# GpSimd's gathers in a graph layer: a loop with copied indices against straight code, and three or four gathers in flight

## The diff under test

GpSimd's program in the graph layer is written out as straight code: the waits compare with constants in place of loop-dependent values, the column of indices of a gather is read from `srcT` itself, and the copies into `idx` with their semaphores are gone, here and in `expand`. The semaphore steps that paced the loop (`s_paced`) are gone too. A gather waits for the fourth gather before it in place of the third. The group's wait for `s_P` stands where it stood, and the values from `room` are loaded once for eight groups as before.

```diff
-AHEAD = 3
+AHEAD = 4
...
             def ahead(j):
                 if j >= AHEAD:
                     e.wait_ge(s_row[(j - AHEAD) % ROWS], 16 * ((j - AHEAD) // ROWS + 1))
-                e.indirect_dma_start(rows[:, j * H:(j + 1) * H], None, d.feat, bass.IndirectOffsetOnAxis(ap=idx[:, j:j + 1], axis=0)).then_inc(s_row[j % ROWS], 16)
+                e.indirect_dma_start(rows[:, j * H:(j + 1) * H], None, d.feat, bass.IndirectOffsetOnAxis(ap=srcT[:, j:j + 1], axis=0)).then_inc(s_row[j % ROWS], 16)
...
-                    for q in range(EG + 1):
-                        e.tensor_copy(idx[:, q * GB:(q + 1) * GB], srcT[:, q * GB:(q + 1) * GB]).then_inc(s_list, 1)
                     e.wait_ge(s_feat, 16 * NT2)
-                    e.wait_ge(s_list, EG + 1)
...
         @blk.gpsimd
         def _(e):
-            ch = Chain(e, s_pool)
             regs, room_held = ([e.alloc_register(f"{n}{q}") for q in range(IB)] for n in ("room", "room_held"))
-            last = NBLK // (IB * GB) - 1
-
-            def list_in(group, q):
-                ch.add(e.tensor_copy(idx[:, q * GB:(q + 1) * GB], srcT[:, bass.ds(group * GB, GB)]))
-
-            def landed(i, n):
-
-                e.wait_ge(s_row[n % ROWS], i * (IB * GB // ROWS * 16) + (n // ROWS + 1) * 16)
-                e.sem_inc(s_paced, 1)
-
-            def blocks(i):
-                e.load(regs, room[0:1, bass.ds(i * IB, IB)])
-                free = at_least_one(e, regs, room_held)
-                for q in range(0 if later(i) else EG, IB):
-                    if later(i) or q >= RB // GB:
-
-                        e.wait_ge(s_P, free[q])
-                        e.sem_inc(s_turn, 1)
-                    if later(i) or q > EG:
-                        ch.wait()
-                    if q < IB - 1 or not isinstance(i, int) or i < last:
-                        list_in(i * IB + q + 1, (q + 1) % IB)
-                    else:
-                        e.sem_inc(s_turn, 1)
-                    for u in range(GB):
-                        at = (q * GB + u) % RB
-                        landed(i, q * GB + u - AHEAD)
-                        e.indirect_dma_start(rows[:, at * H:(at + 1) * H], None, d.feat, bass.IndirectOffsetOnAxis(ap=idx[:, q * GB + u:q * GB + u + 1], axis=0)).then_inc(s_row[at % ROWS], 16)
...
-            blocks(0)
-            with e.Fori(1, last) as i:
-                ch.base, ch.n = IB * i - EG, 0
-                blocks(i)
-            ch.base, ch.n = IB * last - EG, 0
-            blocks(last)
+
+            def blocks(group):
+
+                if group % IB == 0 or group == EG:
+                    i = group // IB
+                    e.load(regs, room[0:1, i * IB:(i + 1) * IB])
+                    at_least_one(e, regs, room_held)
+                if group >= RB // GB:
+                    e.wait_ge(s_P, room_held[group % IB])
+                    e.sem_inc(s_turn, 1)
+                for j in range(group * GB, (group + 1) * GB):
+                    e.wait_ge(s_row[(j - AHEAD) % ROWS], 16 * ((j - AHEAD) // ROWS + 1))
+                    e.indirect_dma_start(rows[:, j % RB * H:(j % RB + 1) * H], None, d.feat, bass.IndirectOffsetOnAxis(ap=srcT[:, j:j + 1], axis=0)).then_inc(s_row[j % ROWS], 16)
+            for group in range(EG, NBLK // GB):
+                blocks(group)
```

More of the change, by code:

```diff
@@ L647, in _, with expand @@
                 src_columns(q)
-def expand(nc, d, wcd, halfs, win_n, ident, tables, wend, pairs, jcol, wcol, spread, dstS, wgtS, coefS, s_got, s_feat, srcT, idx, rows, s_row):
+def expand(nc, d, wcd, halfs, win_n, ident, tables, wend, pairs, jcol, wcol, spread, dstS, wgtS, coefS, s_got, s_feat, srcT, rows, s_row):
     from contextlib import ExitStack
@@ L699, in expand @@
         s_js, s_cz, s_ctl = sem("js"), sem("ctl_ready"), sem("ctl")
-        s_near, s_list = sem("near_st"), sem("lists")
+        s_near = sem("near_st")
         s_lst = [sem(f"late_st{k}") for k in range(DL)]
@@ L965, in _, with graph_layer @@
             e.tensor_scalar(ident[:, :], ident_i[:, :], 0.0, None, ALU.is_equal)
-def graph_layer(nc, d, a, ctl, pairs, room, wend, srcT, dstS, wgtS, coefS, ident, wb, lw, hb, gw, s_w, logit, choice, mean, rstd, idx, rows, s_row):
+def graph_layer(nc, d, a, ctl, pairs, room, wend, srcT, dstS, wgtS, coefS, ident, wb, lw, hb, gw, s_w, logit, choice, mean, rstd, rows, s_row):
     from contextlib import ExitStack
@@ L1002, in graph_layer @@
         s_in = sem("rows_in")
-        s_pool, s_turn, s_paced, s_zr, s_node = sem("pool"), sem("pool_turn"), sem("pool_paced"), sem("zero"), sem("node")
+        s_turn, s_zr, s_node = sem("pool_turn"), sem("zero"), sem("node")
         s_late = [sem(f"late{k}") for k in range(len(CHUNK))]
@@ L1995, in gnn @@
         srcT = sb("srcT", [P, NBLK], I32)
-        idx = sb("idx", [P, IB * GB], I32)
         rows = sb("rows", [P, RB * H])
@@ L2013, in gnn @@
             coefS = sb("coefS", [P, NEAR * CS * B])
-            expand(nc, d, wcd, halfs, win_n, ident, tables, wend, pairs, jcol, wcol, spread, dstS, wgtS, coefS, got, s_feat, srcT, idx, rows, s_row)
+            expand(nc, d, wcd, halfs, win_n, ident, tables, wend, pairs, jcol, wcol, spread, dstS, wgtS, coefS, got, s_feat, srcT, rows, s_row)
         wb, lw, hb, gw = sb("wb", [P, HC, B, H]), sb("lw", [P, HC, H]), sb("hb", [P, H]), sb("gw", [P, HC, X])
-        graph_layer(nc, d, a, ctl, pairs, room, wend, srcT, dstS, wgtS, coefS, ident, wb, lw, hb, gw, s_w, logit, choice, mean, rstd, idx, rows, s_row)
+        graph_layer(nc, d, a, ctl, pairs, room, wend, srcT, dstS, wgtS, coefS, ident, wb, lw, hb, gw, s_w, logit, choice, mean, rstd, rows, s_row)
 def program(nc, a, out):
```

## What the kernel has to compute

```
w_full = jnp.einsum('rb,bdo->rdo', w_comp, weight)     # 16 types from 8 bases
x_rel = jnp.einsum('nd,rdo->rno', feat, w_full)
msg = x_rel[etypes, src] * norm
agg = jax.ops.segment_sum(msg, dst, num_segments=N)
out = relu(agg + h_bias + feat @ loop_weight)
x = x + out
...
x = x + ffn(layernorm(x))                              # top 2 of 16 experts
```

## Where the time went without the edit

| | before |
|---|---|
| time, median of 3 (lowest to highest) | 3662.63 us (3657.27 to 3668.96) |
| the profiled execution: time, span | 3660.8 us, 3658.9 us |
| mean granted TensorE clock | 0.796 |
| TensorE (PE) busy | 2371.2 us, 65% |
| GpSimd (POOL) busy | 1807.3 us, 49% |
| VectorE (DVE) busy | 965.4 us, 26% |
| ScalarE (ACT) busy | 660.6 us, 18% |
| queue of GpSimd's gathers, share of 16 DMA engines | 23.0% |

### Its profile

One profiled execution on the slowest core, in us unless ns is written; L12 is line 12 of the kernel. 1 busy time (PEld: TensorE's weight loads), 2 busy tenths in 40 slices (PEclk: granted clock), 3 DMA queues, 4 the chain that ended last, 5 costly groups with the idle time before them and its releaser, 6 DMA issues. The chain is left out here.

```text
span 3658.9 us, 43421 instructions
## 1 busy us (share of the span) xinstructions
PE 2371.2 (65%) x11549; PEld 1890.1 (52%) x11550; DVE 965.4 (26%) x2172; ACT 660.6 (18%) x1539; POOL 1807.3 (49%) x2000
## 2 busy tenths in 40 slices
PE   2556775576774564656756464736546546899997
PEld 1445654465663453545545343525324324899986
DVE  6431221111230221222211211212111116333337
ACT  3321121121121111111111011000000003222336
POOL 1453444544444445555555645564664650455545
PEclk9778887787887776878787677767766658999998
DMA  6342222322222223322233323232332335322226
GB/s 200 92 128 62 72 78 74 89 77 72 83 72 72 72 75 100 86 77 82 84 95 88 97 74 101 73 96 67 98 93 64 93 83 194 123 70 69 70 70 235
DMA packets 146270, 338.66 MB, mean 93 GB/s; under 512 B 36674, under 2 KB 56290, under 8 KB 146051
## 3 DMA queue, kind: packets, MB, share of 16 engines
q0 software_dynamic: 89296, 245.33, 23.0%
q1 hardware_dynamic: 39311, 59.54, 4.8%
q10 hardware_dynamic: 17588, 32.88, 2.8%
HBM read 292.84 MB, written 47.97 MB: 93 GB/s over the span
## 5 line engine op out<-in xcount | busy, mean ns | idle before, releaser
L1069 POOL DMA_INDIRECT rows<-feat,idx x1540 | 1462.3, 950 | 554.7 <-issue 517.8
L1278 PE MATMUL psW<-rows,S 128*128 x3920 | 1119.6, 438 | 576.0 <-issue 481.1
L1278 PEld LDWEIGHTS psW<-rows,S 128*128 128x128 f32 x3920 | 815.7, 217 | 874.3 <-issue 768.5
L1150 DVE TENSOR_TENSOR S<-psHere,coefS 128x896 f32<-128x896 f32 x280 | 300.4, 1089 | 2136.0 <-PE psW L1278 1097.4
L1338 ACT COPY z<-psW 128x512 f32<-128x512 f32 x196 | 114.6, 585 | 1935.3 <-remote 1050.2
L1045 POOL COPY idx<-srcT 128x14 int32 (+1 forms) x109 | 21.4, 197 | 767.7 <-PE psW L1278 621.0
L1244 PE MATMUL psG<-wb,zT 128*128 128x256 f32 (+1 forms) x1600 | 374.8, 392 | 33.0 <-issue 24.6
L1244 PEld LDWEIGHTS psG<-wb,zT 128*128 128x128 f32 (+1 forms) x1600 | 311.2, 195 | 89.8 <-issue 30.6
L1231 PE MATMUL psZ<-ident,z 128*128 128x128 f32 x784 | 153.9, 352 | 115.0 <-issue 75.9
L1729 PE MATMUL psH<-xT,w1x 128*128 128x128 f32 x1840 | 226.5, 277 | 0.2
L1729 PEld LDWEIGHTS psH<-xT,w1x 128*128 128x128 f32 x1840 | 216.1, 193 | 2.0 <-issue 1.9
(11 more groups left out here) (284 smaller groups left out, 1634.0 us busy)
## 6 DMA issues: line engine op xcount, KB each, us to landing
rows<-feat,idx POOLq DMA_INDIRECT x1568
g<-expert_rows SPq DMA_DIRECT2D x24, 512.0 KB, 5.4
w1s<-in_L_ffn_w SPq DMA_DIRECT2D x8, 1024.0 KB, 10.0
w2s<-in_L_ffn_w SPq DMA_DIRECT2D x16, 512.0 KB, 10.1
feat<-rows SPq DMA_DIRECT2D x24, 256.0 KB, 3.0
fts<-feat ACTq DMA_DIRECT2D x24, 256.0 KB
h<-in_x ACTq DMA_DIRECT2D x24, 256.0 KB
y_rows<-y ACTq DMA_DIRECT2D x24, 256.0 KB
```

Of the source, the lines that this page charges most:

```text
L1069: e.indirect_dma_start(rows[:, at * H:(at + 1) * H], None, d.feat, bass.IndirectOffsetOnAxis(ap=idx[:, q * GB + u:q * GB + u + 1], axis=0) ...
L1150: e.tensor_tensor(S[h0 + h][:, :].rearrange("p (s b n) -> p s b n", s=U, b=B), both[:, h * U:(h + 1) * U, :].unsqueeze(2).to_broadcast([P, ...
L1278: last = e.matmul(psW[:, bass.ds(bank[u], H)], S[h][:, u * ZC:(u + 1) * ZC], rows[:, bass.ds(slot[u], H)], start=False, stop=True, skip_gr ...
```

## Timing with the edit

The edit cost 1.5% of the run time.

The kernel became slower: 3705.84 us (median of 10, 3695.07 to 3725.00) against 3659.95 us (median of 10, 3620.09 to 3676.05) of the kernel before, a ratio of 1.0146 with a 95% interval of 1.0111 to 1.0182: clear of the noise, and less than 2%. The profiled execution took 3699.18 us, its span is 3697.1 us and the mean granted TensorE clock 0.786.

What follows compares the result with a forecast made beforehand. GpSimd's fixed gather pace, with a ring full for long stretches waiting on TensorE, was taken to bound the graph layer. Savings of 44 and 39 us, some 83 us, half counted as 41 us, gave 3622 us, between 3550 and 3695.

Steps and rivals of the forecast that it cites:

- The gather's own pace stays: GpSimd, graph layer: 950 ns per gather plus a 0.30 us gap stay unchanged, 1540 of them making 1925 of 2804 us.
- GpSimd becomes some 83 us faster: GpSimd, graph layer: 44 us from dropped index copies plus 39 us from shorter gaps before gathers.
- Half of that, 41 us, comes off the end: Kernel's end: half of GpSimd's 83 us counts, as it waits about a quarter of the stage and room waits partly lengthen.
- A fourth gather in flight helps: Gaps before GpSimd's gathers: with the loop gone too, about half of 78 us of landing waits and loop pauses goes, 39 us.
- No copy of indices helps: GpSimd after waits for room: 58 copies at 0.75 us each go, 44 us off the handover from TensorE.
- The counter-case: TensorE, graph layer: its 705.9 us of unexplained gaps lengthen by a tenth, 71 us against 41, to 3693 us; slower: chance 0.24.

## Afterwards

### Why the prediction was wrong

The forecast was 3622 us, some 41 us faster, with 3695 as the upper end; measured were 3706 us, 46 us slower. The main cause: the change took almost the last slack out of GpSimd's stream of gathers, and while gathers are issued back to back, every 1.25 us, TensorE loses its speed. It then steps through its instructions at about 0.70 us each, waiting for nothing that the profile shows, and the ring that GpSimd fills empties later. The gaps of this kind ahead of the weight loads of the edge products grew from 768.5 to 806.6 us, by 38 us, and the span of the profiled execution by 38 us.

- *The gather's own pace stays.* Right: 950 ns before, 947 ns after, with the same 0.30 us of gap.
- *GpSimd becomes some 83 us faster.* Right in kind, too small: its gathers, gaps and copies fell by 129 us, from 2038 to 1910 us.
- *Half of that, 41 us, comes off the end.* This is the step that failed. Nothing came off: GpSimd's waits for a free place in the ring rose by 178 us, from 768 to 946 us, and the time from the first gather to the last became 50 us longer. I took TensorE's pace as given, and it depends on GpSimd's.
- *A fourth gather in flight helps.* Wrong in sign. With that alone the kernel took 2.95% more (2.27 to 3.64%). A gather's landing is seen by SyncE 2.78 us (median) after its start, so that at 1.25 us between starts only 2.2 are in flight, and a limit of three binds only where a landing is later than 3.75 us, as 4% of the landings were in the kernel before (of those that SyncE counted at once). These few waits were slack: of the distances between two gathers 79 lay between 1.35 and 3 us before, 26 with the fourth gather alone, 3 after the whole change.
- *No copy of indices helps.* Wrong in sign as well: straight code without copies and with three in flight took 0.68% more (0.30 to 1.06%).
- *The counter-case: straight code and a deeper queue lengthen TensorE's unexplained gaps, to 3693 us.* Right in direction, with too low a chance, and half right in cause. The gaps grew, and other engines' late releases with them (ScalarE's from 1050 to 1325 us). But the straight code has no part in it that can be seen: with the loop written out and everything else kept, the ratio to the kernel before was 1.0001 (0.9963 to 1.0040). The Trainium skill, page "Runtime: NRT & Kernel Launch", section "Instruction fetch mechanics", says that a taken branch to a target outside the two pages held stalls an engine's fetching, one reason why kernels prefer to be unrolled. For GpSimd's loop of 112 gathers this run shows no such gain.

That the spacing of the gathers sets TensorE's pace is shown by adding slack to the changed kernel in two ways. A wait for the last landing ahead of every fourteenth gather brought the ratio from 1.0146 to 1.0014; ahead of every seventh, to 0.8841, and the stretches in which TensorE's register, semaphore and branch instructions take about 0.70 us went from 957 us in all to 631 and to 6 us. A small operation of GpSimd ahead of each gather, 0.13 us more from gather to gather and no pause, brought it to 0.9484, with stretches of 172 us. In the last two GpSimd spends more time of its own (2330 and 2166 us, against 1910 after the change) and the kernel is far faster than before the change.

The eight kernels side by side: the ratio of the times to the kernel before, and from one profiled execution each the span, the unexplained gaps ahead of the weight loads of the edge products, and the sum of the slow stretches (us), in the order of the span. The executions are not all of one chip, so that spans and ratios differ by up to 2%:

| kernel | ratio | span | gaps | slow stretches |
|---|---|---|---|---|
| after, a pause in every seventh gather | 0.8841 | 3167.3 | 621.7 | 6 |
| after, 0.13 us more between gathers | 0.9484 | 3423.3 | 659.7 | 172 |
| after, a pause in every fourteenth | 1.0014 | 3611.7 | 707.5 | 631 |
| before, loop written out, nothing else | 1.0001 | 3623.9 | 715.0 | 797 |
| after, three gathers in flight | 1.0068 | 3633.4 | 760.0 | 862 |
| before | 1 | 3658.9 | 768.5 | 904 |
| after | 1.0146 | 3697.1 | 806.6 | 957 |
| before, fourth gather alone | 1.0295 | 3715.6 | 830.9 | 904 |

The gaps put all eight in the order of their spans, the stretches all but the last. In the first row GpSimd is the slower side, and its gaps hold waits for rows.

What stays open. The kernel before was not run with the pauses, so how much of the 46 us is the very slack that the change took is argued, not shown; the pauses in every seventh gather and the even spacing gave back far more than the change cost. Why the stretches with the fourth gather alone are no longer than before, at a ratio of 1.0295, is not known, nor why that gather costs 2.95% in the loop and about 0.8% (1.0146 against 1.0068, measured apart) in straight code. Wider spacing also leaves fewer gathers in flight (2.78 / 1.385 = 2.0 in place of 2.2), and no run tells the one from the other. Nor is it shown what the engines share with the gathers: of the 39 slow stretches after the change only 7 held a packet on the trace's instruction queues, or had one in the 1.5 us before.

### What to carry to other kernels

Before making a helper engine faster, look at what its partner does while the helper runs without a break: products that start in even steps far apart, with "issue" as their only releaser, are a reason to suspect that the helper's pace is itself the cost. Then try a slower, broken stream first; here one extra wait in seven gathers took 11.6% off the time of the kernel before. A wait that seldom ends last may still be what keeps another engine going.

### What the runs showed of the hardware

- With GpSimd's gathers of 128 rows of 1 KB started 1.25 us apart, instructions of TensorE and SyncE with medians of 17 to 207 ns take about 0.70 us, singly, in stretches of up to 110 us.
- At 1.385 us apart (median) these stretches are nearly gone (172 us in place of 957), and at 1.25 us with 3.0 us from start to start at every seventh gather they are gone (6 us). A pause at every fourteenth, at about the same mean distance where no other wait falls, (13 x 1.25 + 3.0) / 14 = 1.38 us, left 631 us on TensorE. That even slack does more than the same slack in lumps is suggested by this and not shown: evenly slowed, GpSimd spent 2166 us of its own, with the pause at every fourteenth 1995 us.
- SyncE comes free sooner than TensorE: of its 1568 steps that count landed rows 246 took over 500 ns after the change, the longest 2096 ns, and none over 307 ns with the pause at every fourteenth gather.
- Releases that the profile calls "remote" go with the stretches: for ScalarE's copies out of the banks 1050 us before, 1325 us after, and 138 us with the pause in every seventh gather.
- Between 500 and 1000 us of the span TensorE was busy for 323 us at a mean granted clock of 0.80 after, and for 424 us at 0.94 with the pause in every seventh gather (a mean over its two levels, 1.2 and 2.4 GHz, as a share of the higher). In a slow stretch, from 2422 to 2470 us after the change, it was busy for 17.5 of 48 us and the granted clock was 0.53.
